# Two staging slots for the w_down strips and one for the QKV weights, with the strips' loads and stores on other DMA queues

## What was changed

The k, v and q weights get one staging buffer instead of two. The strips get two staging and two bfloat16 buffers instead of one, so that a load waits for the cast two strips back and a cast for the store two strips back. The strips' loads are issued from SyncE's queue instead of ScalarE's, ahead of the group's k, v and q loads in program order; their stores are issued from GpSimd's queue.

```diff
-    wstag2 = [A.alloc(NF * 256) for _ in range(2)]
+    wstag2 = [A.alloc(NF * 256)]
...
-    wdp_st = A.alloc(16 * 128)
-    wdp_bf = A.alloc(16 * 64, BF16)
+    wdp_st2 = [A.alloc(16 * 128) for _ in range(2)]
+    wdp_bf2 = [A.alloc(16 * 64, BF16) for _ in range(2)]
...
+            sl2 = s_ % 2
             srcw = wd[qi * 2048:(qi + 1) * 2048, fcw * 128:(fcw + 1) * 128]\
                 .rearrange("(c p) d -> p c d", p=128)
-            t_wpl = kb.dma("scalar", wdp_st[:].rearrange("p (c d) -> p c d", d=128),
-                           srcw, "dWQ0" if s_ % 2 == 0 else "dWQ1",
-                           [wdp_cast.get(s_ - 1)] + (xn_done if s_ == 0 else []))
-            t_wpc = E("vector", lambda e: e.tensor_copy(wdp_bf[:], wdp_st[:]),
-                      [t_wpl, wdp_spill.get(s_ - 1)], "DVE")
+            t_wpl = kb.dma("sync", wdp_st2[sl2][:].rearrange("p (c d) -> p c d", d=128),
+                           srcw, "dWQ0" if sl2 == 0 else "dWQ1",
+                           [wdp_cast.get(s_ - 2)] + (xn_done if s_ == 0 else []))
+            t_wpc = E("vector", lambda e, sl2=sl2: e.tensor_copy(
+                wdp_bf2[sl2][:], wdp_st2[sl2][:]),
+                [t_wpl, wdp_spill.get(s_ - 2)], "DVE")
             wdp_cast[s_] = t_wpc
-            t_wps = kb.dma("scalar", d_wdb[:, s_ * 2048:(s_ + 1) * 2048],
-                           wdp_bf[:], "dWDS0" if s_ % 2 == 0 else "dWDS1", [t_wpc])
+            t_wps = kb.dma("gpsimd", d_wdb[:, s_ * 2048:(s_ + 1) * 2048],
+                           wdp_bf2[sl2][:], "dWDS0" if sl2 == 0 else "dWDS1", [t_wpc])
             wdp_spill[s_] = t_wps
...
-            sl = (3 * g + wi) % 2
+            sl = 0
```

## What the kernel has to compute

```python
xn = layernorm(x)
q, k, v = split(xn @ w_atten.T)          # 16 heads of 128
q, k = rope(q), rope(k)
s = softmax(causal(q @ k.T / sqrt(128))) @ v
s = s @ w_proj.T
h = silu(xn @ w_gate) * (xn @ w_up)
h = keep_largest_2_of_4(h)               # by magnitude, along the inner width
g = silu(h @ w_down)
out = x + s * g
```

## Baseline

| | value |
|---|---|
| time, median of 2 runs | 4139.72 us (4128.45 to 4150.99) |
| profiled execution, its own time | 4102.29 us |
| profiled execution, span of the slowest core | 4100.7 us |
| spans of the 8 cores | 4004.0 to 4100.7 us |
| TensorE matmul busy | 2808.5 us (68%) |
| VectorE busy | 1328.7 us (32%) |
| ScalarE busy | 603.9 us (15%) |
| moved by DMA | 466.98 MB, mean 114 GB/s |
| share of the chain that ended last: loads from w_down (wd) | 12% |
| the 64 strip casts (L331), busy | 78.6 us, 1228 ns each |
| idle time of VectorE before those casts, waiting for wd | 517.0 us |

### Its profile

The page is one execution under the profiler, slowest core; times in us unless marked ns, Lnnn a source line. Parts: engine busy times, 40 slices in busy tenths (PEclk is TensorE's granted clock), DMA queues, the critical chain, the costliest instruction groups (busy, mean ns, idle before and its releaser), DMA issues.

```text
span 4100.7 us, 34928 instructions; the slowest of 8 cores (4004.0 to 4100.7 us)
## 1 busy us (share of the span) xinstructions
PE 2808.5 (68%) x12592; PEld 1206.7 (29%) x12592; DVE 1328.7 (32%) x2087; ACT 603.9 (15%) x1102; POOL 189.2 (5%) x292
## 2 busy tenths in 40 slices
PE   2238285482946828377384768889888888599698
PEld 0014041230413204041131223434333333244244
DVE  4521131311313122131321016565666657400000
ACT  1102112020211302113021101111111111100000
POOL 0000000000000000000000100010000101001010
PEclk7569697796977859688697989999999999799899
DMA  4260421405124060330405255555646465356564
GB/s 155 89 177 3 116 72 46 144 5 143 45 66 122 4 185 3 82 107 16 133 3 177 90 147 138 145 132 131 145 111 158 107 138 138 99 197 214 201 209 163
DMA packets 513480, 466.98 MB, mean 114 GB/s; under 512 B 10144, under 2 KB 468896, under 8 KB 508832
## 3 DMA queue, kind: packets, MB, share of 16 engines
q1 hardware_dynamic: 354080, 309.54, 27.1%
q10 hardware_dynamic: 141312, 100.67, 8.8%
q0 software_dynamic: 17920, 54.54, 3.9%
HBM read 393.41 MB, written 71.30 MB: 113 GB/s over the span
## 4 chain that ended last, share of the span: by engine, by line
PE 54%; DMA 21%; DVE 14%; issue 6%; SPq 2%; ACT 2%; ACTq 1%; DVEq 0%; POOLq 0%
DMA arena<-wd 12%; PE ps L721 12%; PE ps L808 11%; PE ps L366 8%; PE ps L420 6%; PE ps L467 4%; DMA d_hT<-arena 4%; PE ps L484 3%; PE ps L490 3%; PE ps L455 3%; DVE arena L502 3%; PE ps L563 2%; SPq L66 2%; DVE arena L331 2%; DMA arena<-wgu 1%
## 5 line engine op out<-in xcount | busy, mean ns | idle before, releaser
L721 PE MATMUL ps<-arena 128*128 128x512 bf16 x4096 | 963.7, 394 | 29.7 <-DVE arena L697 29.7
L366 PE MATMUL ps<-arena 128*128 128x512 bf16 x1536 | 365.1, 393 | 645.2 <-DVE arena L346 645.2
L721 PEld LDWEIGHTS ps<-arena 128*128 128x128 bf16 x4096 | 412.3, 102 | 526.8 <-issue 92.4
L808 PE MATMUL ps<-arena 128*128 128x512 bf16 x2048 | 455.1, 385 | 78.7 <-DMA arena<-d_wdb 78.7
L366 PEld LDWEIGHTS ps<-arena 128*128 128x128 bf16 x1536 | 152.7, 100 | 850.6 <-issue 680.4
L502 DVE RECIPROCAL arena<-ps 1x512 f32<-1x512 f32 x32 | 107.1, 3346 | 756.8 <-PE ps L484 756.8
L808 PEld LDWEIGHTS ps<-arena 128*128 128x128 bf16 x2048 | 206.7, 101 | 326.8 <-issue 85.8
L471 ACT ACTIVATE arena<-ps 128x512 bf16<-128x512 f32 x384 | 229.3, 597 | 315.8 <-PE ps L467 313.0
L331 DVE CAST arena<-arena 128x2048 bf16<-128x2048 f32 x64 | 78.6, 1228 | 517.0 <-DMA arena<-wd 517.0
L420 PE MATMUL ps<-arena 128*128 128x256 bf16 x2048 | 231.1, 274 | 0.0
L420 PEld LDWEIGHTS ps<-arena 128*128 128x128 bf16 x2048 | 202.3, 99 | 28.3
(11 more groups left out here) (70 smaller groups left out, 1747.8 us busy)
## 6 DMA issues: line engine op xcount, KB each, us to landing
arena<-wgu SPq DMA_DIRECT2D x128, 1024.0 KB, 14.3
arena<-wd ACTq DMA_DIRECT2D x64, 1024.0 KB, 7.3
arena<-d_wdb SPq DMA_DIRECT2D x32, 2048.0 KB, 10.5
d_wdb<-arena ACTq DMA_DIRECT2D x64, 512.0 KB, 3.5
arena<-xT SPq DMA_DIRECT2D x4, 4096.0 KB, 15.7
arena<-wkT SPq DMA_DIRECT2D x8, 2048.0 KB, 13.5
arena<-wvT SPq DMA_DIRECT2D x8, 2048.0 KB, 9.7
arena<-wqT SPq DMA_DIRECT2D x8, 2048.0 KB, 9.2
```

Source lines behind the costliest of these rows:

```text
L366: tok = E("tensor", lambda e, f=f, h2=h2, bank=bank, tile=tile, wv_=wv_: e.matmul(ps[bank][:], wv_[:, f, h2 * 128:(h2 + 1) * 128], xnv[:, ...
L721: tok = E("tensor", lambda e, f=f, tc=tc, bank=bank, gv=gv: e.matmul(ps[bank][:], xnv[:, f, tc * 128:(tc + 1) * 128], gv[:, f, :], start=( ...
L808: tok = E("tensor", lambda e, ic=ic, bank=bank, wdv=wdv: e.matmul(ps[bank][:], wdv[:, ic, :], hTv[:, ic, :], start=(ic == 0), stop=(ic == ...
```

## Expected

TensorE was taken to stand still at each of eight head groups' start, behind VectorE's program-order casts. 29 - 8 - 11 - 1 = 9 us per group, 72 us, with the first group 80 us: 4060 us, range 3995 to 4125.

## On the chip

The changed kernel took 4072.75 us (median of 12 runs, 4032.37 to 4230.46) against 4157.02 us for the kernel before (median of 10). On the 4139.72 us of before that is 79 us saved (61 to 98): faster clear of noise, and 2% is inside the interval.

What follows compares the result with a forecast made beforehand.

Steps and rivals of the forecast that it cites:

- The strips' saving: Head of each phase 2 head group: eight w_down strips take 40 us instead of 69.4, saving 29 us per group.
- The k weights behind the strips in SyncE's queue: Head of each group: k's 2 MB load comes behind strip 7 instead of early, about 8 us more.
- One weight buffer instead of two: From k cast to ropes: v's load waits for the k cast, q's for the v cast, 11 us more per group.
- The clock after the second stop: After the wait for v and q, TensorE's clock is perhaps lowered again, 1 us more per group.
- The stores are off the path: Strips' stores moved to GpSimd's queue: no cost, since a cast waits only for the store two strips back.
- The sum: Whole kernel: 9 us saved per group, 72 us over eight groups, 80 us with a few more for the first.
- The rival, that the loads do not overlap: Strips keep 9 us each, 18 us saved against 20 or more added: about 4165 us; no separate chance given.

## Afterwards

### Why the prediction was right

**The main cause.** The kernel got faster because a second staging and bfloat16 buffer let two w_down strips be in flight at the head of each head group, where TensorE stands still. The eight strips take 44.4 us there instead of 72.1 us. With the second strip buffer taken away again and the queues left as changed, they took 71.2 us and the whole kernel 1.017 times the time before. About 20 us per group of the 27.7 us were given back: the k weights now come behind the strips (7.7 us), and v and q, with one staging buffer, are loaded one after the other's cast (12.1 us). Net 7.8 us in each of eight groups, 63 us; the ratio was 0.981 (0.976 to 0.985), or 79 us.

**The strips' saving, forecast 29 us per group: right, 27.7.** It was built of two strips loaded ahead, a third cast that ends 10 us into the stop, and 6 us for each further one, from 5.4 us of DMA time per strip. In the changed kernel the third cast ended at 12.4 us and the later ones stood 6.2 us apart, by the mean of groups 2 to 8. In the second group of core 7 they stood 6.6 us apart, with the DMA engines 0.90 busy and moving 254 GB/s. With an eighth of the stores in groups 2 to 8 the mean distance fell to 4.8 us, so an estimate from bytes was the right kind.

**The k weights behind the strips in SyncE's queue, forecast 8 us: right, 7.7.** With the strips left on ScalarE's queue and only the second weight buffer taken away, k waited for nothing; with the queues as changed and one strip buffer it waited 5.2 us. So the queue makes this wait, not the weight buffer.

**One weight buffer instead of two, forecast 11 us: right, 12.1.** In the kernel before, with nothing but the second weight buffer taken away, the stretch from the k cast to the first rope operation grew from 14.2 to 25.2 us. In the changed kernel, with two weight buffers again, it fell from 26.3 to 16.4 us.

**The clock after the second stop, forecast 1 us: right, 1.5 us.** While v and q are loaded, TensorE does three units of the k projection (16 matmuls each) and stands still again, for 11.6 us in the second group. The stretches of core 7 in the changed kernel, and one of TensorE's rows:

```profile
510.00:514.40 4.40, 0.00 (x0) 0.00 (x0) 2.18 (x1) 0.00 (x0) 0.00 (x0) 0.50 1.03 287
514.40:520.00 5.60, 4.14 (x13) 1.62 (x14) 4.68 (x8) 0.59 (x1) 0.00 (x0) 0.60 0.72 191
520.00:530.00 10.00, 10.00 (x48) 4.47 (x47) 5.21 (x8) 1.76 (x3) 0.00 (x0) 1.00 0.01 2
```

```profile
515.86 0.58 PE L390 MATMUL ps<-arena 128*128 128x512 bf16 x1 [11.62 <-DVE arena L396]
516.24 4.93 PE L368 MATMUL ps<-arena 128*128 128x512 bf16 x16
```

The granted clock is 0.50, its lower level of 1.2 GHz, in the stop, and 1.00 (2.4 GHz) again from 520 on; the first 16 matmuls behind the stop take 4.93 us, the later groups of 16 take 3.62 us on the same core. Before, the clock was 1.00 at this place:

```profile
533.00:538.00 5.00, 4.71 (x22) 2.16 (x23) 4.07 (x7) 0.88 (x2) 0.00 (x0) 1.00 1.03 327
```

With two weight buffers in the changed kernel the second stop was 2.9 us, the clock right behind it 1.00, and the next 16 matmuls took 3.62 us. What is left of a group's time is 163.2 to 163.6 us in every kernel with one weight buffer and 162.1 us in both with two.

**"The stores are off the path": not quite.** The claim was that a cast waits only for the store two strips back, long done. But behind the two casts that need no waiting, two stores and two loads are issued almost at once. A store takes 9.2 us to land instead of 3.5, and in the second group of core 7 the third cast is released by one, 10.9 us after VectorE fell idle. That wait hardly counts. With the stores issued by ScalarE the third cast of that group (on core 4) was released by its load, after 11.7 us, and the strips took 46.1 us. What the stores cost is their share of what the DMA engines move: with an eighth of them the strips of groups 2 to 8 took 33.8 us instead of about 43. The forecast had that share in its 6 us per strip, so the sum changed little.

**The sum, forecast 80 us for 79 measured: the mechanism was right, the closeness luck.** Stops and clock by the trace give 63 - 12 = 51 us for a mean core. Per group the strips saved 1.3 us less than forecast, the missing weight buffer cost 1.1 us more and the clock 0.5 us more, and 8 us in all had been added for the first group, whose longer strips are already in the mean. But the time is that of the slowest core, which the forecast did not treat apart, and the cores of the kernel before are spread wider: they end the eight head groups at 2140 to 2185 us, against 2110 to 2119 us on cores 4 to 7 of the changed kernel. The slowest core so gained 66 us there, which lies in the measured interval of 61 to 98 us; the 51 us do not. Runs on one chip show the same, by their averages: with ScalarE issuing the stores, which left the stretches nearly as in the changed kernel, the mean core was 59 us faster than before (4039 against 4098 us) and the slowest 103 us (4079 against 4182 us). How much of the 66 us reaches the end is not shown, since the cores of before took another 1851 to 1915 us behind the head groups.

**The rival, that the loads do not overlap (4165 us): refuted.** They do: with two in flight the casts stood 6.2 us apart and not the 9 us that the rival kept. Where loads could not overlap, in the kernel with one strip buffer, it was slower than before.

### What to carry to other kernels

Where an in-order engine stages weights at the head of a stage, count what the DMA engines move in that stretch: at 0.62 busy with one load in flight, a second buffer paid and brought them to 0.9; there, fewer bytes shortened the stretch further. That a third buffer would bring little is an expectation, not a result. A buffer bought by giving up another is priced by the chain it makes: here load, cast, load, cast for three weights cost 12 us a group, over 40% of what the new buffer gained, and both fit once small scratch tiles were shared. Loads and stores spread over other issuing queues gained nothing: with one strip buffer the store took 7.6 us to land instead of 3.5, and each strip 0.7 us more. Two strip buffers with the queues as before, which might have spared k its wait of 7.7 us, were not tried.

### What the runs showed of the hardware

A store of 512 KB took 3.5 us to land when it was issued 0.4 us ahead of a 1 MB load on the same queue. It took 7.6 us when GpSimd issued it 0.5 us behind a single load from SyncE's queue, and beside two such loads 9.2 us from GpSimd and 8.5 us from ScalarE. A store of 64 KB beside two loads still took 6.8 us. Whether the order or the separate queue made the step from 3.5 to 7.6 us, the runs leave open. In the kernel with one strip buffer the distance between casts rose together with it, from 9.0 to 9.7 us.

The spread of the cores was not expected. The slowest core was 36 to 88 us above the mean of the cores in the runs of the kernel before, and 17 to 51 us in those of the changed one; in the only such run of the kernel before with one weight buffer it was 19 us, so that its slowest core took 4184.9 us although its mean core lost 59 to 76 us. In the profile of before the cores that end the eight head groups last (2181 to 2185 us) are those with the longest strips (72.7 to 74.5 us per group, against 69.4 to 70.8 us for the earliest three). Why the strips differ by core when one load is in flight was not tested, and the runs leave it open.
